# Thirteen more products with zeros on TensorE ahead of two transposes of attention maxima

**Profiler page.** One profiled execution on the slowest core, in us unless ns is written; L12 is line 12 of the kernel. 1 busy time (PEld: TensorE's weight loads), 2 busy tenths in 40 slices (PEclk: granted clock), 3 DMA queues, 4 the chain that ended last, 5 costly groups with the idle time before them and its releaser, 6 DMA issues.

```text
span 160.8 us, 2770 instructions; the slowest of 8 cores (156.5 to 160.8 us)
## 1 busy us (share of the span) xinstructions
PE 141.4 (88%) x959; PEld 89.4 (56%) x959; DVE 111.0 (69%) x310; ACT 92.6 (58%) x221; POOL 47.7 (30%) x89
## 2 busy tenths in 40 slices
PE   6579997999999878899994986999999899889980
PEld 2156675677656555365552764877766546446320
DVE  5675969558775436687689998587996704766682
ACT  8215296768875753451574572787886784445230
POOL 7411046476634770501000133033360130040000
PEclk9999999999999999999999598799999999999999
DMA  5720000000000000000000000000000000000101
GB/s 89 219 83 0 0 0 0 4 2 8 0 0 0 0 4 0 0 4 0 0 0 2 0 0 4 0 0 0 0 6 0 0 4 0 2 0 0 37 0 33
DMA packets 1678, 2.01 MB, mean 13 GB/s; under 512 B 128, under 2 KB 1280, under 8 KB 1664
## 3 DMA queue, kind: packets, MB, share of 16 engines
q1 hardware_dynamic: 1664, 1.83, 4.4%
HBM read 1.57 MB, written 0.26 MB: 11 GB/s over the span
## 4 chain that ended last, share of the span: by engine, by line
PE 62%; DVE 19%; ACT 9%; issue 4%; DMA 3%; POOL 1%; SPq 1%; DVEq 0%
PE ps L222 8%; PE ps L412 7%; PE ps L361 7%; PE ps L393 6%; DVE rmax L569 5%; PE ps L374 4%; DMA const_in<-const 3%; ACT probs L494 3%; PE ps L735 2%; PE ps L779 2%; PE ps L390 2%; PE ps L765 2%; PE ps L330 2%; PE ps L331 2%; PE ps L334 2%
## 5 line engine op out<-in xcount | busy, mean ns | idle before, releaser
L494 ACT ACTIVATE probs<-ps 128x384 f32<-128x384 f32 (+1 forms) x64 | 33.4, 542 | 16.0 <-PE ps L393 8.0
L569 DVE TENSOR_REDUCE rmax<-ps 128x2 f32<-128x512 f32 (+1 forms) x56 | 36.6, 686 | 8.5 <-PE ps L365 4.7
L222 PE MATMUL ps<-zeros_h 128*128 128x512 bf16 x103 | 33.0, 428 | 1.4 <-POOL zeros_h L155 1.4
L646 POOL TENSOR_TENSOR km<-qk,const_in 96x512 fp32r<-96x512 f32 (+1 forms) x13 | 16.0, 1234 | 35.5 <-DVE qk L550 18.5
L361 PE MATMUL ps<-km,qk 96*128 96x512 f32 x56 | 23.4, 470 | 0.6 <-ACT km L478 0.3
L256 POOL TENSOR_TENSOR rstd<-veps,minus_half 128x2 f32<-128x2 f32 x8 | 5.7, 717 | 49.5 <-DVE veps L251 49.4
L412 PE MATMUL ps<-probs,vx 128*32 128x256 f32 (+1 forms) x256 | 17.8, 358 | 1.0 <-DVE probs L585 1.0
L393 PE MATMUL ps<-qk,km 128*128 128x256 f32 x64 | 14.9, 334 | 0.7 <-ACT probs L494 0.7
L393 PEld LDWEIGHTS ps<-qk,km 128*128 128x128 f32 x64 | 11.6, 214 | 5.9 <-issue 2.3
L222 PEld LDWEIGHTS ps<-zeros_h 128*128 128x128 bf16 x103 | 9.2, 108 | 9.6 <-issue 5.0
L374 PE MATMUL ps<-const_in,mw 128*32 128x128 f32 x64 | 10.0, 279 | 4.1 <-DVE mw L577 4.0
(11 more groups left out here) (132 smaller groups left out, 260.2 us busy)
## 6 DMA issues: line engine op xcount, KB each, us to landing
wf_in<-weights_f SPq DMA_DIRECT2D x1, 436.0 KB, 6.6
wb_in<-weights_b SPq DMA_DIRECT2D x1, 389.0 KB, 7.0
X<-x_in SPq DMA_DIRECT2D x2, 128.0 KB, 3.9
wa_in<-weights_a SPq DMA_DIRECT2D x1, 256.0 KB, 4.7
y_out<-X SPq DMA_DIRECT2D x2, 128.0 KB, 1.9
const_in<-const SPq DMA_DIRECT2D x1, 194.5 KB, 5.2
```

The source lines that it names most:

```text
L222: nc.tensor.matmul(S["ps"][0:rows, bank, :], S["zeros_h"][:, 0:rows], S["zeros_h"][:], start=True, stop=True)
L494: act.activation(probs[:, u % 2, i, 0:cols], ST[i % 2][:, 0:cols], ACT.Exp, scale=scale).then_inc(S["ex"], 1)
L569: dve.reduce_max(rmax[:, u % 2, t, heads], MX[n % 3][:, 0:cols].rearrange("p (i k) -> p i k", k=keys), AX).then_inc(S["red"], 1)
L646: pool.tensor_tensor(km[0:SL, g, 0:n, :], qk[0:SL, g, 1, :].bitcast(F32).unsqueeze(1).broadcast_to([SL, n, T]), S["const"]["head_rows"][0: ...
```

**Old kernel.**

| what | value |
| --- | --- |
| time, median of 3 runs | 162.05 us (161.8 to 162.1) |
| profiled execution: its own time | 162.6 us |
| profiled execution: span of the slowest core (core 0) | 160.8 us |
| mean granted TensorE clock of core 0 | 0.978 |
| core 2: span, mean granted clock | 156.5 us, 0.998 |
| the other six cores: spans, clocks | 159.0 to 160.1 us, 0.959 to 0.970 |
| busy on core 0: TensorE, VectorE, ScalarE, GpSimd | 88%, 69%, 58%, 30% |
| products with zeros (line 222) on core 0 | 103, 33.0 us busy |

**Reference program.**

```python
x = x + attn_a(layernorm(x), w_qkv, w_out)          # 16 heads of 8, causal
x = x + ffn(layernorm(x), ...)                      # 3 cycles of a coupling net
x = x + attn_b(layernorm(x), gamma, beta, W_qkv, b_qkv, W_proj, b_proj)
x = x + ffn(layernorm(x), ...)

# attn_b, per head
scores = jnp.einsum('bhqd,bhkd->bhqk', q, k) * SCALE
scores = scores - jnp.max(scores, axis=-1, keepdims=True)
attn = jnp.exp(scores)
attn = attn / jnp.maximum(jnp.sum(attn, axis=-1, keepdims=True), 1e-12)
ctx = jnp.einsum('bhqk,bhkd->bhqd', attn, v)
```

**Patch.** Two calls of `busy` issue more products. The one ahead of the first `turn_max` of the second attention issues nine instead of three into bank 2; a new one, with seven products into bank 6, stands ahead of the second `turn_max` of that attention. `first_unit` is called once, for the second attention.

```diff
@@ first_unit
             busy(6, 3)
             att.scores_for_max(B, 1, 3)
             att.make_qk(B, 3)
+            busy(6, 7)
             att.turn_max(B, 1)
             att.scores_for_max(B, 2, 0)
             att.scores_for_max(B, 2, 1)
@@ TensorE's program
         ffs[0].layer4(1, 2)
         att.scores_for_max(NB, 0, 3)
         att.make_v(NB)
-        busy(2, 3)
+        busy(2, 9)
         att.turn_max(NB, 0)
         busy(2, 2)
         first_unit(NB)
```

**Predicted.** Where the change acts, TensorE waits for VectorE, which sets the first two turns; TensorE's clock is the second matter. 162.05 - 1.27 = 160.8 us, stated as 160.9 us because another core may become slowest; range 160.3 to 161.7 us.

**Outcome.** The kernel now needs 0.64% less time.

| what | before | after |
| --- | --- | --- |
| time, median | 162.1 us (161.65 to 162.83, 17 runs) | 161.07 us (160.3 to 161.79, 17 runs) |
| ratio, 95% interval | | 0.9936 (0.9921 to 0.9951) |
| profiled execution: its own time | 162.6 us | 161.05 us |
| profiled execution: spans of the cores | 156.5 to 160.8 us | 158.0 to 159.3 us |

A forecast was written before the change was run, and what follows sets the result against it.

The forecast's parts named there:

- the products fit the waits: Ahead of the second attention's first two turns: six products need up to 1.39 of 2.15 us, seven up to 1.62 of 1.85.
- The price of 1.27 us: From second to third turn of maxima, core 0 takes 5.57 us, core 2 4.30 us; the second clock fall costs 1.27 us.
- 0.1 us for the slowest core being another one: Whole kernel: 160.9 us forecast instead of 160.8 us, since another core may become the slowest and gain a little less.
- The first fall costs nothing, VectorE hides it: From first to second turn, cores 0 and 2 take 9.59 and 9.60 us, so core 0's first clock fall costs nothing.
- a long fall behind the first wait as the way to a loss: Clock stays low, seven products take some 3.2 us, second turn 1.4 us or more late: about 163.5 us; chance slower 0.08.
- the first turn itself has slack: Eighteen-product forecast: first turn about 1.0 us later, later 1.28 us wait shrinks to about 0.3, time 161.1, at most 161.3 us.

**Why the prediction was right, and where one step fell short.**

The forecast was 160.9 us, between 160.3 and 161.7 us, and the time is 161.07 us.

**Main cause.** The change gains by keeping TensorE's clock at 1.00 behind two waits of 2.15 and 1.85 us, in which TensorE stands idle until VectorE has the row maxima that it is to turn. In the kernel before, on five of the eight cores of the profile, the clock fell to 0.50 (the 1.2 GHz level) behind the second wait, and the work from the second to the third turn of maxima, which lies on the path to the end, took 5.57 to 5.61 instead of 4.30 us; on two more it stayed low so long behind the first wait that the second turn came 0.97 us late. With seven products in the second wait, and six more in the first, all eight cores kept 1.00 and took 4.29 or 4.30 us. With the six alone the time was 162.25 us, as before the change; in one and the same execution a core whose clock fell needed 5.56 us for the stretch and a core whose clock stayed 4.29 us, behind the same 1.85 us of idle time. The Trainium skill (TensorE: Matmul & The Clock Gate, "What's actually happening") says that a gate passes half or all of TensorE's clock pulses according to how busy the engine has lately been; the traces agree in the direction: behind the second wait, left unfilled, seven of eight cores fell to 0.50, and with it filled none did.

**That the products fit the waits** was right. They were put at no more than 0.231 us each and cost 0.217 to 0.219 us; 0.85 and 0.32 us of the waits remained. The second wait is a real limit: with fourteen products there the second turn came 1.12 us late and the time was 162.25 us, the whole gain lost.

**The price of 1.27 us,** read as the difference of two cores of the profile before, was right for a core that falls behind the second wait: 5.56 against 4.29 us. For the slowest core it was somewhat too large, 1.03 us. Over the executions, the mean span of a core fell from 159.62 to 158.36 us, 1.26 us, and that of the slowest of eight from 160.36 to 159.32 us, 1.04 us. In the profile after, the spread is there before the stretch begins: the first turn comes at 86.94 us on core 1 and at 88.21 us on core 2, and from the third turn to the end they take 57.2 us alike. Of these 1.27 us, 1.23 us are there by the first turn of maxima of the first attention (16.79 us on core 1, 18.02 us on core 2); in the windows from 8 to 14 us core 2 shows 0.50 throughout, core 1 only part of the time. The forecast allowed 0.1 us for the slowest core being another one. That the slowest core gains less than the average was measured. One part may be that a core with the long first fall had 0.97 us to win and not 1.27; how often such a core was the slowest is not on record, and what makes the start vary was not isolated. So it is partly luck that the forecast came as near as 0.17 us.

**"The first fall costs nothing, VectorE hides it"** was the step that fell short. It was read from core 0 alone, where the clock was back at about 92.4 us, soon after the scores for the second unit's maxima began. In the same profile, cores 4 and 7 kept 0.50 for longer. Core 7 (timeline of TensorE, ScalarE and VectorE, then a window):

```profile
87.89 0.62 PE L374 MATMUL ps<-const_in,mw 128*32 128x128 f32 x4 [2.14 <-DVE mw L577]
...
95.50 0.60 ACT L494 ACTIVATE probs<-ps 128x512 f32<-128x512 f32 x1 [1.54 <-PE ps L393]
...
96.00 0.56 ACT L455 ACTIVATE xh<-ps,wb_in 128x256 fp32r<-128x256 f32 x1
...
96.59 0.54 DVE L536 TENSOR_SCALAR xnT<-ps,wb_in 128x256 f32<-128x256 f32 x1 [0.82 <-ACT xh L455]
...
98.46 0.62 PE L374 MATMUL ps<-const_in,mw 128*32 128x128 f32 x4 [1.17 <-DVE mw L577]
...
102.76 0.30 PE L374 MATMUL ps<-const_in,mw 128*32 128x128 f32 x1
```

```profile
94.00:95.00 1.00, 1.00 (x4) 0.81 (x3) 0.95 (x2) 0.00 (x0) 1.00 (x1) 0.50 0.00 0
```

The delay went mainly through ScalarE: it waited 1.54 us for scores from the slow TensorE, so its next write, `xh`, came late, and VectorE stood idle for 0.82 us until that was there, ahead of the last piece of the second unit's maxima. The second turn came 10.57 us after the first, 0.97 us late. These two cores then had no second fall, so that each core paid once, in one place or the other. Nor could the first group of products be left out. With the seven products alone, four cores of the profile had the long low clock behind the first wait, their second turn came 10.81 to 10.89 us after the first, and the slowest core gained nothing: 162.18 us, ratio 0.9986 (0.9960 to 1.0012). Of that delay of 1.21 to 1.29 us against 9.60 us, 0.97 us is the long fall's own, as on cores 4 and 7, and only the rest, 0.24 to 0.32 us, is the products'. The prediction had named a long fall behind the first wait as the way to a loss, but through products at half speed, 1.4 us late or more; here they ran at full speed (1.68 us for seven) and were merely issued late. Neither half gains by itself; together they take 1.03 us off.

**That the first turn itself has slack** is right. With nine products more ahead of it than after the change, it came 1.03 us late, a later wait of 1.28 us shrank to 0.26 us, and the time stayed at 161.0 us (four runs).

**What to carry to other kernels.**

Price a fall of the clock in the stretch behind the wait, not in the wait: take the same stretch on a core or in an execution where the clock stayed up, and look at every core before calling a fall hidden, since the slowest one decides. Products with zeros are free only up to the end of the wait, so fill a wait that is on the path with some margin (here 0.32 of 1.85 us was left), and treat neighbouring waits together, because a fall behind the first one moves the work that stands ahead of the second.

**What was not expected of the hardware.**

The clock in the records seems to miss a fall at times. In the profile before, a window of core 0 near the start shows 1.00, while products of that window follow each other at 0.21 us (timeline of TensorE, core 0). On core 2 the same ones follow at 0.12 us.

```profile
10.00:12.00 2.00, 2.00 (x9) 1.49 (x8) 0.89 (x4) 0.38 (x1) 0.70 (x1) 1.00 0.00 0
```

```profile
11.29 0.41 PE L330 MATMUL ps<-xh,wqkha 128*96 128x256 f32 x1
11.50 0.41 PE L331 MATMUL ps<-xh,wqkla 128*96 128x256 f32 x1
```

```profile
9.56 0.28 PE L330 MATMUL ps<-xh,wqkha 128*96 128x256 f32 x1
9.68 0.28 PE L331 MATMUL ps<-xh,wqkla 128*96 128x256 f32 x1
```

Core 1 has this pair 0.21 us apart too (10.06 and 10.27 us), with a recorded clock of 0.50 from 10 to 11 us. So a recorded 1.00 should be held against the pitch of equal products, and a core's mean clock may be too high: core 0 had one of 0.978 and was the slowest. The Trainium skill (TensorE: Matmul & The Clock Gate, "Seeing it yourself") says that recorded clock events have been seen to be unreliable on this chip; these rows agree.
